# Cross-attention with softmax over 1500 keys: mask added in ScalarE's copies, maximum and shift of a third of the keys in one VectorE operation, value products moved ahead

**Profiler page.** One profiled execution on the slowest core, in us unless ns is written; L12 is line 12 of the kernel. 1 busy time (PEld: TensorE's weight loads), 2 busy tenths in 40 slices (PEclk: granted clock), 3 DMA queues, 4 the chain that ended last, 5 costly groups with the idle time before them and its releaser, 6 DMA issues.

```text
span 473.0 us, 14399 instructions; the slowest of 8 cores (464.4 to 473.0 us)
## 1 busy us (share of the span) xinstructions
PE 419.6 (89%) x6489; PEld 362.7 (77%) x6489; DVE 336.1 (71%) x573; ACT 256.3 (54%) x426; POOL 65.1 (14%) x38
## 2 busy tenths in 40 slices
PE   1899989978899998989899999979898999998562
PEld 1798978868797987878798989868696978897341
DVE  2355575896777675878767677798767476888783
ACT  3535283763827382664738383856536282767342
POOL 1320000072200000053200000062200000032302
PEclk9999999998999998989999999999999999999856
DMA  7980000042110000024010000042300000000001
GB/s 179 269 256 1 1 3 3 1 132 57 38 40 3 2 3 1 1 88 130 5 45 3 2 3 1 1 149 68 114 2 3 2 1 3 1 3 1 1 1 40
DMA packets 5726, 19.65 MB, mean 42 GB/s; under 512 B 738, under 2 KB 866, under 8 KB 5410
## 3 DMA queue, kind: packets, MB, share of 16 engines
q1 hardware_dynamic: 5666, 18.75, 13.3%
HBM read 18.28 MB, written 0.46 MB: 40 GB/s over the span
## 4 chain that ended last, share of the span: by engine, by line
PE 70%; DVE 12%; ACT 7%; issue 6%; DMA 3%; POOL 1%; SPq 0%; DVEq 0%; ACTq 0%
PE ps_keys L348 8%; PE ps_k L306 6%; PE ps_o L382 6%; DVE top_sb L644 6%; PE ps_k L308 5%; PE ps_k L307 5%; PE ps_v L331 5%; PE ps_v L330 5%; PE ps_v L329 5%; PE ps_k L329 3%; PE ps_k L331 3%; PE ps_k L330 3%; DVE p_ring_sb L659 3%; PE ps_m L364 3%; ACT p_ring_sb L515 3%
## 5 line engine op out<-in xcount | busy, mean ns | idle before, releaser
L644 DVE SCALAR_TENSOR_TENSOR top_sb<-p_ring_sb,mask_bias_sb,top_sb 125x448 f32<-125x448 f32 x176 | 141.5, 804 | 45.0 <-ACT p_ring_sb L508 39.9
L659 DVE SCALAR_TENSOR_TENSOR p_ring_sb<-p_ring_sb,mask_bias_sb,ps_m 125x448 f32<-125x448 f32 x192 | 115.0, 675 | 25.4 <-PE ps_m L364 25.4
L515 ACT ACTIVATE p_ring_sb<-p_ring_sb 125x1792 f32<-125x1792 f32 x48 | 82.9, 1730 | 50.1 <-DVE p_ring_sb L659 50.1
L508 ACT COPY p_ring_sb<-ps_keys 125x448 f32<-125x448 f32 x192 | 89.1, 569 | 38.2 <-PE ps_keys L348 38.1
L772 POOL TENSOR_TENSOR c_lo_sb<-raw_sb,c_hi_sb 128x1000 fp32r<-128x1000 f32 x19 | 43.9, 2320 | 272.8 <-ACT c_hi_sb L477 272.8
L329 PE MATMUL ps_v<-wv_hi_sb,c_hi_sb 128*125 128x256 f32 x248 | 75.2, 303 | 0.0
L331 PE MATMUL ps_v<-wv_hi_sb,c_lo_sb 128*125 128x256 f32 x248 | 69.9, 282 | 0.0
L330 PE MATMUL ps_v<-wv_lo_sb,c_hi_sb 128*125 128x256 f32 x248 | 69.8, 281 | 0.0
L348 PE MATMUL ps_keys<-q_sb_sb,k_sb_sb 32*125 32x112 f32 x1536 | 56.5, 281 | 6.3 <-issue 6.1
L348 PEld LDWEIGHTS ps_keys<-q_sb_sb,k_sb_sb 32*125 32x125 f32 x1536 | 47.4, 184 | 16.3 <-issue 12.9
L382 PEld LDWEIGHTS ps_o<-p_ring_sb,v_sb_sb 125*32 125x32 f32 x3072 | 40.8, 112 | 18.9 <-issue 16.8
(11 more groups left out here) (100 smaller groups left out, 538.0 us busy)
## 6 DMA issues: line engine op xcount, KB each, us to landing
raw_sb<-ctxT SPq DMA_DIRECT2D x21, 500.0 KB, 4.1
v_sb_sb<-ctxT SPq DMA_DIRECT2D x3, 500.0 KB, 12.0
p_ring_sb<-wvT SPq DMA_DIRECT2D x2, 512.0 KB, 13.0
p_ring_sb<-wqT SPq DMA_DIRECT2D x1, 1024.0 KB, 15.1
wo_out_sb<-woT SPq DMA_DIRECT2D x1, 1024.0 KB, 4.9
p_ring_sb<-wkT SPq DMA_DIRECT2D x1, 768.0 KB, 15.5
p_ring_sb<-xT SPq DMA_DIRECT2D x1, 448.0 KB, 13.1
y_sb<-x_rows SPq DMA_DIRECT2D x1, 448.0 KB, 5.9
```

Source lines behind the costliest of these rows:

```text
L508: nc.scalar.copy(p_ring[0:SC, t % 2, j, i * SH:(i + 1) * SH], ps_keys[j][0:SC, 0:SH * PW].rearrange("p (c n) -> p c n", c=SH)).then_inc(sc ...
L515: nc.scalar.activation(some, some, ACT.Exp).then_inc(exp_done, 1)
L644: nc.vector.scalar_tensor_tensor(out=best, in0=scores(t, c), scalar=mask_of(t, c), in1=best, op0=ALU.add, op1=ALU.max).then_inc(top_ready, 1)
L659: nc.vector.scalar_tensor_tensor(out=scores(t, c), in0=scores(t, c), scalar=mask_of(t, c), in1=ps_m[0:SC, 0:NJ * PW].rearrange("p (j n) -> ...
```

**Timings so far.**

| | us |
|---|---|
| time, median of 3 runs (lowest to highest) | 470.85 (470.66 to 472.69) |
| the profiled execution's own time | 474.76 |
| its span on the slowest core | 473.0 |
| spans of the eight cores | 464.4 to 473.0 |
| TensorE matmul busy | 419.6 (89%) |
| VectorE busy | 336.1 (71%) |
| ScalarE busy | 256.3 (54%) |
| GpSimd busy | 65.1 (14%) |
| last 43 us (430 to 473): TensorE, VectorE, ScalarE busy | 23.5, 30.3, 19.0 |
| granted clock of TensorE: from 72 to 100, from 430 to 473 | 1.00, 0.73 |

**Computes.**

```python
B, L, S, H, NH, HD = 32, 56, 1500, 512, 32, 16
Q = (x @ Wq.T + bq).reshape(B, L, NH, HD)
K = (ctx @ Wk.T + bk).reshape(B, S, NH, HD)
V = (ctx @ Wv.T + bv).reshape(B, S, NH, HD)
scores = jnp.einsum('blhd,bvhd->bhlv', Q, K) / sqrt(HD)
scores = jnp.where(mask != 0, scores, -inf)          # mask: (B, S)
a = softmax(scores, axis=-1)
y = x + jnp.einsum('bhlv,bvhd->blhd', a, V).reshape(B, L, H) @ Wo.T + bo
out = (y - mean(y)) / sqrt(var(y) + 1e-5) * ln_g + ln_b
```

**Modification.** ScalarE's copies of the scores go by chunk instead of by head pair, over all four PSUM banks at once, and add the mask as a bias. The maximum over a third of the keys is one `tensor_reduce` of 4 chunks, merged by two further operations a round; its running value lies in PSUM. The shift of a third is one `tensor_tensor`. `times_v(t - 1)` moves ahead of the scores of the second third; `turn_top` comes after 5 steps of the value projection instead of 10, `spread_top` after 11 instead of 16. The exponentials of the second third move into the round before; the first third of the last round's scores and its maximum move into the round before it. `normalise` moves behind the shifts, in the last round ahead of `row_top`, and the last one ahead of the reciprocal of the root. Left out below: the declarations, and the renaming of the four score banks to one tensor where the queries are projected.

```diff
         k_sb = sb("k_sb", [P, S])
 
         q_sb = sb("q_sb", [P, NG, B, 2, L])
+        first_top = sb("first_top", [P, NJ, PW])
+        part_top = sb("part_top", [P, 2, NJ, PW])
         top = sb("top", [P, NJ, PW])
-        top_row = sb("top_row", [P, NJ])
         diag = sb("diag", [P, NJ, PW])
         ones = sb("ones", [P, SC])
         o_swap = sb("o_swap", [P, 3, L])
...
 
         ps_k = psum("ps_k", [P, 512])
         ps_v = psum("ps_v", [P, 512])
-        ps_keys = [psum(f"ps_keys{j}", [P, 512]) for j in range(NJ)]
+        ps_keys = psum("ps_keys", [P, NJ, 512])
         ps_m = psum("ps_m", [P, 512])
         ps_o = psum("ps_o", [P, 512])
+        top_row = ps_m[0:PW, NJ * SC:NJ * SC + NJ]
         out_banks = [ps_k, ps_v]
 
         wk_loaded = [sem(f"wk_loaded{i}") for i in range(2)]
...
                 if t == 0 and i == 0:
                     pe.wait_ge(q_ready, 2 * NG)
                 if t or i:
-                    pe.wait_ge(scores_ready, NJ * (t * NQ + i))
+                    pe.wait_ge(scores_ready, SH * (t * NQ + i))
                 for c in range(SH):
                     key = i * SQ + c * SC
-                    for low, high in ((0, PC),):
-                        for j in range(NJ):
-                            rows = slice(32 * j, 32 * j + 32)
-                            mm = nc.tensor.matmul(
-                                ps_keys[j][low:high, c * PW:(c + 1) * PW], k_sb[rows, key + low:key + high],
-                                q_sb[rows, g, b].rearrange("p h l -> p (h l)"),
-                                start=True, stop=True, skip_group_check=True)
+                    for j in range(NJ):
+                        rows = slice(32 * j, 32 * j + 32)
+                        mm = nc.tensor.matmul(
+                            ps_keys[0:SC, j, c * PW:(c + 1) * PW], k_sb[rows, key:key + SC],
+                            q_sb[rows, g, b].rearrange("p h l -> p (h l)"),
+                            start=True, stop=True, skip_group_check=True)
                 mm.then_inc(keys_done, 1)
 
             def turn_top(t):
-                pe.wait_ge(top_ready, NCH * (t + 1))
+                pe.wait_ge(top_ready, t + 1)
                 if t:
-                    pe.wait_ge(shifted, NCH * t)
+                    pe.wait_ge(shifted, NQ * t)
                 for j in range(NJ):
                     mm = nc.tensor.transpose(ps_m[0:PW, j * SC:(j + 1) * SC], top[0:SC, j], ident[0:SC, 0:SC])
                 mm.then_inc(top_turned, 1)
...
             for t in range(LAST):
                 score(t, 0)
                 project_k(t + 1, 0)
+                if t:
+                    times_v(t - 1)
                 score(t, 1)
                 project_k(t + 1, 1)
-                if t:
-                    times_v(t - 1)
                 score(t, 2)
                 project_k(t + 1, 2)
-                project_v(t + 1, 0, 10)
+                project_v(t + 1, 0, 5)
                 turn_top(t)
-                project_v(t + 1, 10, 16)
+                if t == LAST - 1:
+                    score(LAST, 0)
+                project_v(t + 1, 5, 11)
                 spread_top(t)
-                project_v(t + 1, 16, 24)
-
-            score(LAST, 0)
+                project_v(t + 1, 11, 24)
+
+            score(LAST, 1)
             out_product(0, 0)
             out_product(0, 1)
-            score(LAST, 1)
+            score(LAST, 2)
             times_v(LAST - 1)
-            score(LAST, 2)
             out_product(0, 2)
             out_product(0, 3)
             out_product(1, 0)
...
                 act.wait_ge(keys_done, t * NQ + i + 1)
                 if t >= 2:
                     act.wait_ge(pv_done, t - 1)
-                for j in range(NJ):
-                    nc.scalar.copy(p_ring[0:SC, t % 2, j, i * SH:(i + 1) * SH],
-                                   ps_keys[j][0:SC, 0:SH * PW].rearrange("p (c n) -> p c n", c=SH)).then_inc(
-                                       scores_ready, 1)
+                if t == 0 and i == 0:
+                    act.wait_ge(mask_ready, 1)
+                for c in range(SH):
+                    at = t // NG * NCH + i * SH + c
+                    nc.scalar.activation(scores(t, i * SH + c), ps_keys[0:SC, :, c * PW:(c + 1) * PW], ACT.Identity,
+                                         bias=mask_bias[0:SC, at:at + 1]).then_inc(scores_ready, 1)
 
             def exps(t, i):
-                act.wait_ge(shifted, t * NCH + (i + 1) * SH)
+                act.wait_ge(shifted, t * NQ + i + 1)
                 some = scores(t, slice(i * SH, (i + 1) * SH)).rearrange("p j c n -> p j (c n)")
                 nc.scalar.activation(some, some, ACT.Exp).then_inc(exp_done, 1)
 
...
                 ahead = g == NG - 1 and b < B - 1
                 evict_scores(t, 0)
                 if t:
-                    exps(t - 1, 1)
+                    exps(t - 1, 2)
                 evict_k(t + 1, 0)
-                if t:
-                    exps(t - 1, 2)
-                evict_scores(t, 1)
-                if g == 0 and b:
-                    split_hi(b, 5)
                 if ahead:
                     split_hi(b + 1, 0)
-                evict_k(t + 1, 1)
+                elif g == 0 and b:
+                    split_hi(b, 5)
+                evict_scores(t, 1)
                 if ahead:
                     split_hi(b + 1, 1)
+                evict_k(t + 1, 1)
                 evict_scores(t, 2)
                 if ahead:
                     split_hi(b + 1, 2)
                 evict_k(t + 1, 2)
                 if t == LAST - 1:
+                    evict_scores(LAST, 0)
                     split_wo_hi(0)
                     split_att_hi(slice(0, NG), slice(0, TR), 2 * NG)
                     split_wo_hi(1)
                 evict_v(t + 1, 0)
                 if ahead:
                     split_hi(b + 1, 3)
+                exps(t, 0)
                 if t == LAST - 1:
                     split_wo_hi(2)
-                    split_wo_hi(3)
                 evict_v(t + 1, 1)
+                exps(t, 1)
                 if ahead:
                     split_hi(b + 1, 4)
-                exps(t, 0)
+                if t == LAST - 1:
+                    split_wo_hi(3)
                 evict_v(t + 1, 2)
 
-            evict_scores(LAST, 0)
-            exps(LAST - 1, 1)
+            evict_scores(LAST, 1)
             exps(LAST - 1, 2)
-            evict_scores(LAST, 1)
             evict_scores(LAST, 2)
             for g in range(2):
                 split_att_hi(g, slice(TR, NX), T - NG + g + 1)
...
                 nc.vector.tensor_tensor(c_lo[:, :, keys], piece(0, i), c_hi[:, :, keys].bitcast(F32),
                                         ALU.subtract).then_inc(c_lo_ready_v, 1)
 
-            def mask_of(t, c):
-                at = t // NG * NCH + c
-                return mask_bias[0:SC, at:at + 1]
-
-            def chunk_top(t, c):
-
-                if c % SH == 0:
-                    dve.wait_ge(scores_ready, NJ * (t * NQ + c // SH + 1))
-                if t or c:
-                    dve.wait_ge(top_ready, t * NCH + c)
-                best = top[0:SC]
-                if c == 0:
-                    nc.vector.tensor_scalar(best, scores(t, c), mask_of(t, c), FLOOR, ALU.add, ALU.max).then_inc(
-                        top_ready, 1)
-                else:
-                    nc.vector.scalar_tensor_tensor(out=best, in0=scores(t, c), scalar=mask_of(t, c), in1=best,
-                                                   op0=ALU.add, op1=ALU.max).then_inc(top_ready, 1)
+            def round_top(t, i):
+
+
+                best = first_top[0:SC] if t == LAST else ps_m[0:SC, 0:NJ * PW].rearrange("p (j n) -> p j n", j=NJ)
+                some = scores(t, slice(i * SH, (i + 1) * SH)).rearrange("p j c n -> p j n c")
+                if i == 0 and 0 < t < LAST:
+                    dve.wait_ge(shifted, t * NQ)
+                dve.wait_ge(scores_ready, (t * NQ + i + 1) * SH)
+                nc.vector.tensor_reduce(part_top[0:SC, i - 1] if i else best, some, AX.X, ALU.max).then_inc(part_top_ready, 1)
+                if i:
+                    dve.wait_ge(part_top_ready, t * NQ + i + 1)
+                    if i == 2:
+                        dve.wait_ge(two_top_ready, t + 1)
+                    nc.vector.scalar_tensor_tensor(
+                        out=top[0:SC] if i == 2 else best, in0=best, scalar=FLOOR, in1=part_top[0:SC, i - 1],
+                        op0=ALU.max, op1=ALU.max).then_inc(top_ready if i == 2 else two_top_ready, 1)
 
             def row_top(t):
                 dve.wait_ge(top_turned, t + 1)
-                nc.vector.tensor_reduce(top_row[0:PW, :], ps_m[0:PW, 0:NJ * SC].rearrange("p (j n) -> p j n", j=NJ),
+                nc.vector.tensor_reduce(top_row, ps_m[0:PW, 0:NJ * SC].rearrange("p (j n) -> p j n", j=NJ),
                                         AX.X, ALU.max).then_inc(top_row_ready, 1)
                 dve.wait_ge(top_row_ready, t + 1)
```

(40 more changed lines are left out.)

**Effect.** Slower: a run takes 4.6% more time than it did.

| | before | after |
|---|---|---|
| time, median of 4 runs, us | 470.75 | 493.42 (492.20 to 494.19) |
| the profiled execution's own time | 474.76 | 492.76 |
| span, median of the eight cores | 466.6 | 488.6 |
| start of the turn of round 14, median of the eight cores | 417.1 | 438.5 |
| from there to the end, median of the eight cores | 49.5 | 49.8 |

The ratio is 1.0456, with an interval of 1.0404 to 1.0509: 22.7 us slower, outside the forecast range of 458 to 475 us. Executions in which the cores of a die took longer at a lower granted clock are left out of every ratio. The medians over the cores put 21.4 us of the loss ahead of the last turn but one, that of round 14 (438.5 - 417.1), and 0.3 us behind it: the loss is one of the middle rounds, about 1.5 us in each.

The account below looks back on a forecast made before the run. TensorE was taken to bound the middle rounds, and the chain through VectorE and ScalarE the last 43 us. 470.85 - 5.6 (waits removed) + 5.6 (new waits) - 4.4 (end) gave about 466.5 us, range 458 to 475.

**Why the prediction was wrong.**

The main cause: the wide maximum reads its four chunks 448 bytes apart, and took 3.36 us where a reduction over as many adjacent elements takes 2.02. TensorE waited for it 1.7 us before nearly every one of the sixteen turns, 26.2 us in all. With adjacent elements in the reductions, a mask of zero, and nothing else of the order or the sizes changed, it waited 5.5 us, and the kernel ran at 0.9996 of the time before (0.9955 to 1.0037) instead of 1.0456. That run's output isn't the reference's. With the strided reductions taken as two plain maxima, which keep the result, the ratio was 1.0126.

- **TensorE bounds the middle rounds, and a saving on VectorE counts only where TensorE waits.** Right as a way to read the profile; the change itself made VectorE a part of the bound. TensorE's waits for the maximum went from 5.6 to 21.8 us between 70 and 430 us, and 21.4 us of the loss stand ahead of the turn of round 14, the last but one, at which TensorE turns the maximum to cross the partitions.
- **A wide maximum reads 1792 elements, so it takes 2.0 us, and VectorE is freed some 4 us a round.** This step failed: it took 3.36 us, and VectorE's busy time rose from 336.1 to 346.4 us. The forecast took the price from a reduction over 125 adjacent elements in PSUM (679 ns for 500) and carried it to a reduction in SBUF whose neighbours lie 448 bytes apart. Measured by itself behind the end of the program, such a read costs 1.67 ns for each further element against 1.04. The number of elements was right, the access pattern wasn't part of the reckoning. The wide shift, which reads adjacent elements, took the 2.02 us that the same reckoning gave.
- **Copies, maximum and merge take 4.5 to 5.1 us against 4.55 us of TensorE's work, which leaves 0.4 us of wait a round.** The mechanism and the cover were right (4.7 us measured); with the reduction at 2.02 us the wait was 0.34 us a round, 5.5 in all, beside the 5.6 forecast. With 3.36 us it was 1.7. The forecast also said how the kernel could end slower: the maximum, stretched beside GpSimd and behind slow copies, would hold TensorE 1 us a round. That named the right wait at too small a size, and GpSimd wasn't the reason: the reductions took 3.41 us beside its splits of the next row's input and 3.35 without.
- **Four copies take 1.7 us at best, 2.3 by their mean, and the mask moves into copies that ScalarE makes anyway.** The 1.7 us, read from the chain before, left out the start of the first copy, which overlapped the operation before it: four copies alone take 1.84 us, and 2.21 with the bias. The mask isn't free on the path to the turn: with the bias left out of the copies as well, the kernel with adjacent reductions ran at 0.9876 of the time before, some 5.6 us less.
- **The end gains 4.4 us: the last exponentials come 3.3 us forward, and the table load leaves the chain, worth 1.1.** The first term failed too. From the turn of round 14 to the end the kernel before took 49.5 us, the changed one 49.8, and with adjacent reductions 47.8, so the gain was 1.7 and the slow reduction took it back; with two plain maxima it was 2.5. On the slowest cores the last exponentials ended 37.8 us after that turn before, 38.9 in the changed kernel and 36.9 with adjacent reductions. One reason shows in the chain: the early first maximum of the last round stands ahead of the shifts of the round before, so those start 6.0 us after the turn with adjacent reductions and 7.5 in the changed kernel, against 3.8 before. The table load did leave the chain: from the last exponentials to VectorE's last operation it took 9.0 us before, 7.8 in the changed kernel and 8.4 with adjacent reductions. So with the reduction at 2.0 us, as forecast, the kernel only equalled the time before.

The chain before (start us, us, what; the turn of round 14 began at 423.46):

```profile
427.25 0.05 DVE p_ring_sb L659
...
459.56 1.70 ACT p_ring_sb L515
```

In the changed kernel:

```profile
441.27 0.64 PE ps_m L361 x4
441.91 1.11 PE ps_keys L350 x32
...
445.29 3.46 DVE first_top_sb L641
448.75 1.94 DVE p_ring_sb L664
...
478.47 1.71 ACT p_ring_sb L520
```

And with adjacent reductions:

```profile
423.46 0.64 PE ps_m L361 x4
424.10 1.11 PE ps_keys L350 x32
...
427.48 2.02 DVE first_top_sb L642
429.50 1.94 DVE p_ring_sb L665
...
458.66 1.71 ACT p_ring_sb L520
```

Putting the turn back behind 10 steps of the value projection instead of 5, with the slow reduction kept, gave 488.4 us: it emptied the wait for the maximum and filled those for exponentials, normalisation and ScalarE. So the place of the turn wasn't what cost the time, and couldn't buy it back. Three things stay open. One is why the reduction takes 3.36 us inside the kernel and 3.18 behind its end. Another is why TensorE, from the first turn to that of round 14, is busy some 3.3 us longer than before for as many products, with the strided and with the adjacent reductions alike. The third is what the ratio of 1.0126 with two plain maxima is made of. Waits for the maximum alone don't explain it: in that stretch, as a mean over the cores, they were 6.0 us against 6.6 before, while TensorE was busy 350.9 us against 345.0.

**What to carry to other kernels.**

Price an operation by its access pattern, not by its element count alone: a merge of several narrow operations into a wide one is only as good as the step of its innermost reads, and a row of the same operation at another step is no price for it. Where one engine's work hides a path through two others, reckon the slack of each round in tenths of a microsecond: here 0.4 us of slower copies and 1.3 us of slower maximum made up the wait of 1.7 us in a round, and these waits were most of the loss. When moving TensorE's work only moves its wait, as it did with the turn put back, shorten an operation in the loop.

**What the runs showed of the hardware.**

- A VectorE reduction from SBUF in float32 takes 1.04 ns for each further element where neighbours are adjacent and 1.67 ns at a step of 448 bytes; the number of groups, 4 or 448, made no difference (2020 ns both for 1792 elements).
- A ScalarE copy of 448 columns from PSUM costs 0.09 us more as an Identity with a bias from SBUF (2.21 against 1.84 us for four), whether it reads one bank or four. The Trainium skill, ScalarE: Activation LUTs, section What ACT_TABLE_LOAD costs, puts a pointer operand at about 93 ns; (2.21 - 1.84) / 4 = 0.0925 us agrees.
- A VectorE maximum of 448 elements with two SBUF inputs that began beside GpSimd's split took 2.45 to 2.48 us, in six cases, instead of 0.63; the strided reduction, with one input, took 3.41 us beside the split and 3.35 without, the adjacent one 2.02 either way. The Trainium skill, SBUF — State Buffer, section Who interferes with whom, says that two SBUF inputs contend with a GpSimd operation that reads SBUF and that one input doesn't; these rows agree.
